# Attention's first two batches in another order, and queries and keys back from DRAM in quarters

## What was changed

The positions of a batch's steps depend on the iteration: the two iterations ahead of batch 0 get an order of their own. In these, the value product, the transposes, the four rope products and the first turned maximum stand at early steps. For batch 0 the four products go to `misc_ps` and to three banks of the still unused ring, and TensorE doesn't wait between them. GpSimd does the rope of batches 0 and 1 ahead of the next batch's root, and now fills rows of `qx[1]`, which ScalarE did. The store of batch 1's combined input (`keep`) moves behind that of batch 2. In all batches `expand` is called for quarters (two head pairs) in place of halves, with a semaphore for each, and TensorE waits for a quarter's.

```diff
-    COUNT, NORM, BACK, PROJECT, V, ROUTE_XT, LOGITS = 1, (7, 10, 13, 16), 21, 24, 28, 38, 41
-    XT, Q, QR, K, KR = 45, 48, 51, 56, 59
-    TURN = (54, 4, 19, 35)
+    COUNT, NORM, BACK, PROJECT, ROUTE_XT, LOGITS = 1, (7, 10, 13, 16), 21, 24, 38, 41
+    USUAL = dict(V=28, XT=45, Q=48, QR=51, K=56, KR=59, TURN=(54, 4, 19, 35))
+    FIRST = {-2: dict(V=None, XT=1, Q=3, QR=5, K=7, KR=9, TURN=(None,) * 4),
+             -1: dict(V=1, XT=3, Q=6, QR=9, K=21, KR=24, TURN=(18,) + (None,) * 3)}
...
+        def steps(t):
+
+            order = FIRST.get(t.u, USUAL)
+            return [order[name] for name in ("V", "XT", "Q", "QR", "K", "KR", "TURN")]
+
+        def product_ps(at, which):
+
+            if at.u or which == 0:
+                return misc_ps[:]
+            return ring_ps[which // 2][:, which % 2, :]
...
-                def expand(at, half):
+                def expand(at, q):
...
-                    slots = slice(half * HALF, (half + 1) * HALF)
+                    slots = slice(2 * q, 2 * q + 2)
...
+                def keep(at):
+                    sp.wait_ge(norm.combined[at.par], at.pair + 1)
+                    sp.dma_start(src_v[at.u], norm.x[at.par][:]).then_inc(kept[at.par], 16)
...
                         expand(at, 0)
+                        expand(at, 1)
                     if at := t.after(0):
                         place_max(at, 2)
                     if at := t.after(1):
-                        expand(at, 1)
+                        expand(at, 2)
+                        expand(at, 3)
...
                     if at := t.after(3):
-                        sp.wait_ge(norm.combined[at.par], at.pair + 1)
-                        sp.dma_start(src_v[at.u], norm.x[at.par][:]).then_inc(kept[at.par], 16)
+                        if at.u != 1:
+                            keep(at)
+                        if at.u == 2:
+                            keep(t.after(2))
...
+                    if (at := t.after(2)) and at.u < 2:
+                        rope(at)
                     if at := t.after(3):
                         norm.root(pool, at)
...
+                    if (at := t.after(2)) and at.u >= 2:
+                        rope(at)
+
+                for low in range(2):
+                    row = 64 * low + MAX_ROW
+                    nc.gpsimd.memset(qx[1][row:row + 32, :, :].bitcast(F32), 0.0).then_inc(q_filled, 1)
+                    pool.wait_ge(q_filled, low + 1)
...
-                    if n % (PAIRS // 2) == 0:
-                        pe.wait_ge(expanded[at.par][n // (PAIRS // 2)], EXPANDS * (at.pair + 1))
+                    if n % QUARTER == 0:
+                        pe.wait_ge(expanded[at.par][n // QUARTER], EXPANDS * (at.pair + 1))
...
                         if ahead and k == QR:
-                            pe.wait_ge(cos_done, ahead.u * 2 + 1)
-                            product(ahead, w["rot"][:, 0, :], qk_done)
+                            if ahead.u:
+                                pe.wait_ge(cos_done, ahead.u * 2 + 1)
+                            product(ahead, 1)
...
-                            if not nxt:
-                                for low in range(2):
-                                    row = 64 * low + MAX_ROW
-                                    nc.scalar.copy(qx[1][row:row + 32, :, :].rearrange("p s t -> p (s t)"),
-                                                   w["q_rest"][row:row + 32, :].to_broadcast([32, SLOTS * T])
-                                                   ).then_inc(q_filled, 1)
```

More of the change, by code:

```diff
@@ L654 @@
 KROWS = 64
-HALF = SLOTS // 2
 def make_heads_weights(nc, ctx, wqk, wv, wo, bo, cos, sin):
@@ L765, in heads_stage @@
         y_stored = [sem(f"y_stored{k}") for k in range(2)]
-        expanded = [[sem(f"expanded{k}{half}") for half in range(2)] for k in range(2)]
+        expanded = [[sem(f"expanded{k}{q}") for q in range(4)] for k in range(2)]
         m_placed = [[sem(f"m_placed{k}{q}") for q in range(4)] for k in range(2)]
@@ L835, in spill @@
                         sp.wait_ge(lo_done, at.u * 2 + n + 1)
-                        for half in range(2):
-                            sp.wait_ge(expanded[at.par][half], EXPANDS * at.pair)
+                        for q in range(4):
+                            sp.wait_ge(expanded[at.par][q], EXPANDS * at.pair)
                         for part, source in enumerate((hi[n], lo[n], hi[n])[:2 + n]):
@@ L857, in expand @@
                                              spilled[at.par, n, par, start:start + 2, :, slots, :]
-                                             .rearrange("l d s t -> (l d) s t")).then_inc(expanded[at.par][half], 16)
+                                             .rearrange("l d s t -> (l d) s t")).then_inc(expanded[at.par][q], 16)
                     sp.wait_ge(k_filled, 1)
@@ L863, in expand @@
                         sp.dma_start(qx[at.par][row:row + 1, slots, :].bitcast(F32),
-                                     kx[0][MAX_ROW + 1:MAX_ROW + 2, 0:HALF, :].bitcast(F32)).then_inc(expanded[at.par][half], 16)
+                                     kx[0][MAX_ROW + 1:MAX_ROW + 2, 0:2, :].bitcast(F32)).then_inc(expanded[at.par][q], 16)
+                def keep(at):
+                    sp.wait_ge(norm.combined[at.par], at.pair + 1)
+                    sp.dma_start(src_v[at.u], norm.x[at.par][:]).then_inc(kept[at.par], 16)
                 def iteration(t):
@@ L905, in _, with rope @@
             def _(pool):
+                def rope(at):
+                    for n in range(2):
+                        pool.wait_ge(sin_done, at.u * 2 + n + 1)
+                        pool.wait_ge(lo_done, at.u * 2 + n)
+                        nc.gpsimd.tensor_tensor(rotated[:], by_cos[:], by_sin[:], ALU.add).then_inc(rope_done, 1)
+                        pool.wait_ge(hi_done, at.u * 2 + n + 1)
+                        nc.gpsimd.tensor_tensor(lo[n][:], rotated[:], hi[n][:].bitcast(F32),
+                                                ALU.subtract).then_inc(lo_done, 1)
                 def iteration(t):
@@ L981, in turn_max, with product @@
                                         const["ident"][:]).then_inc(m_turned, 1)
-                def product(at, weights, done):
-                    nc.tensor.matmul(misc_ps[:], weights, xt[:], start=True, stop=True).then_inc(done, 1)
+                def product(at, which):
+                    weights = w["rot" if which % 2 else "qk"][:, which // 2, :]
+                    nc.tensor.matmul(product_ps(at, which), weights, xt[:], start=True, stop=True).then_inc(qk_done, 1)
                 def iteration(t):
                     past, prev, now, nxt, ahead = [t.after(n) for n in range(-2, 3)]
+                    V, XT, Q, QR, K, KR, TURN = steps(t)
                     for k in range(STEPS):
@@ L1083, in iteration @@
                             pe.wait_ge(xt_copied, ahead.u + 1)
-                            product(ahead, w["qk"][:, 0, :], qk_done)
+                            product(ahead, 0)
                         if ahead and k == QR:
-                            pe.wait_ge(cos_done, ahead.u * 2 + 1)
-                            product(ahead, w["rot"][:, 0, :], qk_done)
+                            if ahead.u:
+                                pe.wait_ge(cos_done, ahead.u * 2 + 1)
+                            product(ahead, 1)
                         if nxt and k == TURN[0]:
@@ L1095, in iteration @@
                         if ahead and k == K:
-                            pe.wait_ge(sin_done, ahead.u * 2 + 1)
+                            if ahead.u:
+                                pe.wait_ge(sin_done, ahead.u * 2 + 1)
                             if nxt:
                                 pe.wait_ge(m_negated, nxt.u * 4 + 1)
-                            product(ahead, w["qk"][:, 1, :], qk_done)
+                            product(ahead, 2)
                         if ahead and k == KR:
-                            pe.wait_ge(cos_done, ahead.u * 2 + 2)
-                            product(ahead, w["rot"][:, 1, :], qk_done)
+                            if ahead.u:
+                                pe.wait_ge(cos_done, ahead.u * 2 + 2)
+                            product(ahead, 3)
                 unrolled(iteration, lead=2, lag=2)
@@ L1131, in iteration @@
                             at = now if q else nxt
-                            if at and k == TURN[q] + 1:
+                            if at and k - 1 == TURN[q]:
                                 act.wait_ge(m_turned, at.u * 4 + q + 1)
@@ L1137, in iteration @@
                                                      scale=-1.0).then_inc(m_negated, 1)
-                        if nxt and k == V + 1:
+                        if nxt and k - 1 == V:
                             act.wait_ge(v_done, nxt.u + 1)
@@ L1198, in iteration @@
                                 dve.wait_ge(rope_done, ahead.u * 2 + n)
```

(4 more changed lines are left out.)

## The program it belongs to

```python
qkv = (x @ w_qkv).reshape(b, t, 3, N_HEADS, D_HEAD)      # 16 heads of 8
q, k, v = (jnp.transpose(qkv[:, :, n], (0, 2, 1, 3)) for n in range(3))
q = _apply_rope(q, cos, sin)
k = _apply_rope(k, cos, sin)
scores = jnp.einsum('bhqd,bhkd->bhqk', q, k) / math.sqrt(D_HEAD)
probs = jax.nn.softmax(scores, axis=-1)
out = jnp.einsum('bhqk,bhkd->bhqd', probs, v)
return jnp.transpose(out, (0, 2, 1, 3)).reshape(b, t, d) @ w_out + b_out
```

## Where the time went without the edit

| | us |
|---|---|
| median of 3 runs (lowest, highest) | 1212.64 (1198.64, 1216.89) |
| profiled execution, its own time | 1214.52 |
| its span | 1212.7 |
| PE busy | 876.4 (72%) |
| DVE busy | 809.0 (67%) |
| ACT busy | 572.3 (47%) |
| POOL busy | 403.7 (33%) |

### Profiler output for the unedited kernel

How to read it: one execution, slowest core, us unless ns; L and a number is a source line. 1 busy time by engine, 2 the same in 40 slices (tenths; PEclk the granted TensorE clock), 3 DMA queues, 4 the chain that set the end, 5 groups by cost and what they waited for, 6 DMA issues and landing times. The chain is left out here.

```text
span 1212.7 us, 19840 instructions
## 1 busy us (share of the span) xinstructions
PE 876.4 (72%) x5072; PEld 495.4 (41%) x5073; DVE 809.0 (67%) x2266; ACT 572.3 (47%) x1085; POOL 403.7 (33%) x457
## 2 busy tenths in 40 slices
PE   2231999722688898889888988871899827579867
PEld 1120788600232333333333333320788714356534
DVE  5455666563587979897988788515566548467654
ACT  1001555460166656665666666631455415444446
POOL 4776466510201113231323131124666601021033
PEclk9999999955599989998999899855899958889979
DMA  9412333228163617271616160002332134211033
GB/s 223 76 52 71 88 87 85 67 88 140 29 105 78 124 45 131 62 135 39 121 44 107 44 107 11 27 19 53 81 89 86 64 110 125 61 36 53 27 111 106
DMA packets 117063, 97.15 MB, mean 80 GB/s; under 512 B 20608, under 2 KB 104576, under 8 KB 114944
## 3 DMA queue, kind: packets, MB, share of 16 engines
q1 hardware_dynamic: 108288, 78.20, 29.5%
q0 software_dynamic: 8704, 18.11, 4.9%
HBM read 54.50 MB, written 41.22 MB: 79 GB/s over the span
## 5 line engine op out<-in xcount | busy, mean ns | idle before, releaser
L1192 DVE TENSOR_REDUCE heads_row_max<-heads_ring_ps 128x2 f32<-128x1024 f32 x256 | 310.4, 1220 | 86.3 <-PE heads_ring_ps L973 85.6
L1118 ACT ACTIVATE heads_prob<-heads_ring_ps 128x1024 f32<-128x1024 f32 x256 | 257.2, 1023 | 154.9 <-PE heads_ring_ps L954 154.8
L973 PE MATMUL heads_ring_ps<-heads_kx,heads_qx 64*128 64x512 f32 x512 | 117.6, 458 | 59.0 <-ACT heads_prob L1118 32.9
L942 PE MATMUL heads_value_ps<-heads_prob,heads_vx 128*32 128x512 f32 x1024 | 147.4, 649 | 5.0 <-ACT heads_prob L1118 4.9
L954 PE MATMUL heads_ring_ps<-heads_qx,heads_kx 64*128 64x512 f32 x512 | 128.8, 505 | 7.2 <-DVE heads_row_max L1192 7.2
L954 PEld LDWEIGHTS heads_ring_ps<-heads_qx,heads_kx 64*128 64x128 f32 x512 | 50.0, 195 | 142.9 <-issue 88.3
L1356 POOL DMA_INDIRECT moe_b_sorted_x<-route_xn,route_at_now x64 | 66.8, 1043 | 110.7 <-DVE route_at_now L1486 81.3
L973 PEld LDWEIGHTS heads_ring_ps<-heads_kx,heads_qx 64*128 64x128 f32 x512 | 52.0, 198 | 93.2 <-ACT heads_prob L1118 44.5
L1765 POOL DMA_INDIRECT moe_a_sorted_y<-moe_a_expert_y,moe_a_expert_place x72 | 68.9, 958 | 49.8 <-issue 30.1
L1765 POOL DMA_INDIRECT moe_b_sorted_y<-moe_b_expert_y,moe_b_expert_place x72 | 68.8, 955 | 43.5 <-issue 29.3
L1356 POOL DMA_INDIRECT moe_a_sorted_x<-route_xn,route_at_now x64 | 65.7, 1027 | 31.8 <-issue 24.5
(11 more groups left out here) (309 smaller groups left out, 1886.6 us busy)
## 6 DMA issues: line engine op xcount, KB each, us to landing
heads_qx<-heads_spilled SPq DMA_DIRECT2D x64, 128.0 KB, 4.1
heads_kx<-heads_spilled SPq DMA_DIRECT2D x64, 128.0 KB, 6.0
heads_spilled<-heads_hi SPq DMA_DIRECT2D x48, 128.0 KB, 2.4
moe_a_expert_x<-moe_a_sorted_x SPq DMA_DIRECT2D x72, 66.0 KB
moe_b_expert_x<-moe_b_sorted_x SPq DMA_DIRECT2D x72, 66.0 KB, 1.8
heads_result<-moe_a_sorted_y SPq DMA_DIRECT2D x8, 512.0 KB, 4.7
heads_spilled<-heads_lo SPq DMA_DIRECT2D x32, 128.0 KB, 2.4
ffn_a_result<-moe_b_sorted_y SPq DMA_DIRECT2D x8, 512.0 KB, 4.2
```

Of the source, the lines that this page charges most:

```text
L942: last = nc.tensor.matmul(value_ps[32 * j:32 * j + 32, :], vx[at.par][:, c, 4 * g + j, :], prob[2 * (s % 2) + j // 2][:, j % 2, :], start= ...
L973: last = nc.tensor.matmul(ring_ps[max_turn(at, n) % 3][:, low, :], rows(qx[at.par], head)[:, tile * P:(tile + 1) * P], rows(kx[at.par], he ...
L1118: nc.scalar.activation(prob[n % 4][:], ring_ps[score_turn(now, n) % 3][:], ACT.Exp, scale=float(DH) ** -0.5).then_inc(exp_done, 1)
L1192: nc.vector.tensor_reduce(row_max[:, q, :, slot % 2, tile], ring_ps[max_turn(at, n) % 3][:], AX_X, ALU.max).then_inc(row_max_done, 1)
```

## Expected

Three serial chains before the first exponential, at granted clock 0.50, bound the start: the third exponential gains about 13 us, earlier full clock and hidden table load 2 to 4 more. Sum: 1212.6 - 16 = 1197 us, range 1188 to 1209.

## On the chip

Faster: a run takes 1.2% less time than it did.

The changed kernel takes 1194.76 us (median of 20 runs, 1182.15 to 1199.32) against 1209.93 us (20 runs, 1196.62 to 1219.21). The ratio is 0.9879, with a 95% interval of 0.9851 to 0.9907: about 14.6 us, or 1.2%, faster. All ratios here are taken over runs in the chip's fast state; that leaves out no run but the two slowest of the 12 with quarters alone (1210.13 and 1210.48 us), whose ratio is flattered by it.

What follows compares the result with a forecast made beforehand.

Steps and rivals of the forecast that it cites:

- the three chains: Before the first exponential: batch 0's rope, its DRAM trip, then sixteen maxima followed by batch 1's projections, run serially.
- a bonus of 2 to 4 us: Start of attention: table load hidden and a denser TensorE perhaps at full clock earlier, 2 to 4 us more.
- Rope chain: Batch 0's rope: turned order and separate PSUM banks, 2.07 us a product; last lo near 271.3, not 277.37; 6 us gained.
- VectorE's work on batch 1 stands in front of the first cosine product: Batch 0's rope: transpose copied by 258.84, but first cosine product waits until 264.79 behind VectorE's batch 1 work.
- The trip through DRAM: Read-back before the maxima: ten half-size transfers still take about 4.8 us to issue but land sooner; about 3 us less.
- The maxima stage: From near 285 us: 26 us of VectorE work, about 30 with in-order stalls; first exponential near 315, not 331.89.
- some of the gain is given back: After the first exponential: batch 2's normalising, behind GpSimd's rope, holds VectorE 3 us; third exponential gains about 13 us.
- the fill of qx leaves ScalarE for an idle GpSimd: Start of attention: the 7.2 us fill of qx moves to an idle GpSimd, off the path.
- The strongest counter-case: Extra read-back issues delay placing each batch's third and fourth maxima, 4 us in seven batches: 1225 us; no separate chance given.

## Looking back

### Why the prediction was right, and which terms were off

The forecast was 1197 us, 16 us under the time before; 1194.76 us was measured, 14.6 us faster by the ratio. The direction, the place and the three chains were right; the gain of each chain was forecast too small (6, 3 and 4 us up to the third exponential, against 7.1, 4.9 and 6.7), one cost of 3.3 us was put at nothing, and a bonus of 2 to 4 us did not come.

**The main cause.** Attention starts with three serial chains in which most engines wait: the rope (rotary positions) of batch 0, its trip through DRAM, and the sixteen row maxima with batch 1's projections behind them. The change shortens all three. The third exponential comes 14.9 us earlier (334.84 to 319.98 us). The parts are 7.1 us from batch 0's rope chain, 4.9 us from the read-back in quarters and 6.7 us from batch 1's projections standing among batch 0's maxima, less 3.8 us lost ahead of them (3.3 us of a new wait on VectorE, and 0.5 us by which the stage itself began later in this profile). Two of the gains were confirmed by a run of their own. Batch 1's projections back behind the maxima (with them batch 0's value product and first turned maximum, all else as changed) put the third exponential 6.6 us later and took 1199.63 us. Quarters alone in the old kernel gave 1204.17 us against 1208.32, with the first product 6.1 us behind the first issue in place of 11.1. The rope's part is read from traces with and without it; no run undid it alone. Behind the third exponential nothing of size was won or lost: the last one comes 13.2 us earlier, and the profiled span is 15.2 us shorter.

**Rope chain, forecast 6 us, measured 7.1.** The step "VectorE's work on batch 1 stands in front of the first cosine product" was right: that product waited until 264.79 us although TensorE had finished its input by 260.97. Now it starts 2.2 us after the transpose is copied. From that copy to the last lo part it was 18.5 us and is 11.4. The forecast had 12.5: four products of 2.07 us one after another, the half clock, then sine, GpSimd and copy. The four took 6.2 us (262.74 to 268.98 us) and not 8.3, since they started 1.87, 1.70 and 1.65 us apart and the last took 1.02 us (the granted clock was 1.00 from 268 to 270 us). Of these 2 us 1 went again: GpSimd was still at the queries' lo part until 270.59, so its sum for the keys started at 270.73 and not right behind the sine.

**The trip through DRAM, forecast 3 us, measured 4.9.** Issuing ten transfers takes the same 4.87 us at either size (282.84 to 287.70 before, 279.56 to 284.43 after). But landing followed 6.2 us behind the last issue and now follows 1.3 us behind it. I had let the landing shrink with the bytes; it shrank more. In the 12 us from the first issue on, the DMA engines were 80 and 107% busy before and about a third after, moving three quarters of the bytes a second. Columns: window, length, PE, PEld, DVE, ACT and POOL busy, granted clock, DMA share, GB/s; first before, then after:

```profile
282.00:288.00 6.00, 0.00 (x0) 0.00 (x0) 0.00 (x0) 0.00 (x0) 0.00 (x0) 0.50 0.80 126
288.00:294.00 6.00, 0.10 (x2) 0.13 (x2) 0.00 (x0) 0.00 (x0) 0.00 (x0) 0.50 1.07 133
```

```profile
279.00:285.00 6.00, 0.00 (x0) 0.00 (x0) 0.00 (x0) 0.00 (x0) 0.00 (x0) 0.50 0.32 90
285.00:291.00 6.00, 5.29 (x19) 3.41 (x19) 2.45 (x2) 1.17 (x2) 0.00 (x0) 0.50 0.38 100
```

**The maxima stage, forecast 30 us to the first exponential, measured 28.6.** It was 38.0 us. The forecast counted VectorE's work and the stalls of in-order engines, and it counted that some of the gain is given back: of the 9.4 us won at the first exponential 6.7 are left at the third, since batch 2's normalisation and the ring hold TensorE 2.4 us there. The forecast had a similar loss, 17 us at the first exponential and 13 at the third, for all parts together; measured were 17.6 and 14.9. Two things end the stage now, almost together. The first negated maxima are ready at 302.85 us, but SyncE issues their placing at 310.22 only: ahead of it in the queue stand the stores of the combined inputs (309.27), which wait for VectorE's combining of batch 2, and the placing lets the first scores start at 312.98. And ScalarE ends batch 1's last hi part at 312.97, right ahead of the table load. So moving the placing ahead of the stores should win little by itself; no run tried it.

**The missing cost: 3.3 us.** One step of the forecast failed outright: the fill of qx leaves ScalarE for an idle GpSimd and is off the path, at no cost. GpSimd was idle, but its first fill starts with the stage, at 240.82 us, and VectorE's copy of 128x8 elements next to it took 3.49 us in place of 0.17. VectorE's own fills and the whole chain queue behind that copy. With GpSimd's fill started behind the copy (1193.78 us in six runs, too few to tell 3 us from 1194.76), the copy took 0.17 us again and the path to the transpose was 3.3 us shorter.

**The bonus that failed: 2 to 4 us.** The table load in front of the first exponential was to be hidden. It still stands directly ahead of it (312.98 to 314.26 us), because ScalarE's queue holds batch 1's hi part in front, which waits on the rope until 312.35. And no earlier full clock paid: granted in part of the maxima stage (a mean of 0.73 for 300 to 310 us), it was gone at the first scores, two matmuls of which took 0.80 us together at 312.98 us, as before the change, and from the third to the last exponential the mean granted clock was 0.94, against 0.95 before. What I had added as a bonus the larger rope and DRAM terms gave, so the sum came out near by errors that offset each other.

**The strongest counter-case did not occur.** The twenty extra issues a batch were to hold back placed maxima, for 1225 us. The stretch from the third to the last exponential shows no such wait: six kernels, three orders and two forms of the read-back line up by the mean clock that TensorE was granted in that stretch, and not by the form.

| kernel | read-back | third to last exponential, us | granted clock in it |
|---|---|---|---|
| new order, halves put back | halves | 455.7 | 0.98 |
| old order, quarters alone | quarters | 462.0 | 0.96 |
| new order, GpSimd's fill later | quarters | 466.7 | 0.95 |
| batch 1 at its usual steps | quarters | 466.9 | 0.95 |
| before | halves | 467.6 | 0.95 |
| changed | quarters | 469.2 | 0.94 |

At 0.95 two kernels with quarters took 466.7 and 466.9 us and the one with halves 467.6: the extra issues are queue time, not path. Why the grants differ between runs is not shown.

**What stays open.** How much of the quarters' 4.9 us is left in the new order. With halves put back, the third exponential came only 2.8 us later (2.4 us counted from the start of the stage), but in that profile TensorE was granted its full clock soon after the first maxima (batch 1's first two products took 1.12 and 1.13 us), while in the changed kernel's the same two took 2.07 and 2.08 us. Three traces suggest that the clock made the difference. From the first product to the start of the four row maxima behind these two products it was 12.83 us with the changed kernel, 11.64 us in the profile with GpSimd's fill later (quarters as well, products of 1.78 and 1.48 us) and 10.27 us with halves and products of 1.12 and 1.13 us. The stretch shrinks with the products in either form of the read-back, so the 2.6 us may well be the clock's and the quarters worth their whole 4.9 us. That is inferred; the medians, 1197.26 and 1194.76 us, allow both values. Untested by themselves are also the new order of the stores (`keep`) and of GpSimd's rope.

### What to carry to other kernels

In a software-pipelined stage look at the iterations ahead of the first full one: the steady order is tuned to share engines, and there nothing is to be shared, so an order of their own that starts the first unit's chain at once and lays the second unit's preparation into the first one's is worth about the idle time it covers, here 7.1 us of the rope and 6.7 us of the maxima. Count what an operation moved to an idle engine stands beside, not only what it stands behind: the cheapest instruction of a busy engine can be held for the whole of it. Where a transfer gates a start, cut it so that the first consumer waits for the first piece alone, which was worth 4.9 us here.

### What the runs showed of the hardware

A GpSimd fill (32x4096, 3.5 us) held a 0.17 us VectorE copy from SBUF to SBUF for 3.49 us and didn't lengthen VectorE's fills at all (3.47 us with and without it). The Trainium skill, "SBUF — State Buffer", section "Who interferes with whom", says that VectorE and GpSimd share a pair of ports under an exclusive lock, which a copy in a two-port mode takes and an operation with at most one SBUF input outside such modes doesn't. By that rule the fills aren't held, and the copy is if it ran in such a mode, which no row shows; the trace agrees with both.

The Trainium skill states in the same section of that page that a VectorE instruction with two SBUF inputs contends with a GpSimd instruction that reads SBUF. The trace agrees: four combining steps took 2.62 us next to GpSimd's rope additions, and four of the same form took 1.01 us with GpSimd idle. Both are in the timeline of the kernel after, batch 0's first and then batch 1's:

```profile
254.65 1.01 DVE L1942 SCALAR_TENSOR_TENSOR heads_before<-heads_result,moe_a_tables_gate,heads_before 128x128 f32<-128x128 f32 x4
...
269.90 2.62 DVE L1942 SCALAR_TENSOR_TENSOR heads_before<-heads_result,moe_a_tables_gate,heads_before 128x128 f32<-128x128 f32 x4
```

The same 8.4 MB each of queries and keys, read back in transfers of 64 KB in place of 128 KB took less of the DMA engines, not more: the queue's packets filled 25.6% of 16 engines' span after and in the other three runs with quarters between 25.6 and 25.8%, against 29.5% before and 29.9% with the halves put back. The median landing fell from 4.1 and 6.0 us to 2.3 and 2.2 us. Why the smaller packets are cheaper no run here shows.
